# Recommender self-attention: the attend as 64x64 matmuls on four quarters of the array, with half of v moved between partition halves

## The chip, the cores and the metric

The kernel runs on one core of one Trainium2 chip. The metric is the time of one execution on the device in microseconds (us); lower is better. The core has a matrix engine (TensorE, PE in the profile; its weight loads are listed apart as PEld), three engines for elementwise work (ScalarE or ACT, VectorE or DVE, GpSimd or POOL), and a queue (SyncE, SP) that here only issues DMAs.

## The reference

The input x holds 2048 batches of 64 rows of 128 features, in 32-bit floats. Per batch the reference computes

```python
q = jnp.einsum('bmd,de->bme', x, Wq)
k = jnp.einsum('bmd,de->bme', x, Wk)
v = jnp.einsum('bmd,de->bme', x, Wv)
r = jnp.einsum('bmd,de->bme', x, Wr)
scores = jnp.einsum('bme,bne->bmn', q, k)
alphas = jax.nn.softmax(scores, axis=2)
new_e = jnp.einsum('bmn,bne->bme', alphas, v)
return jax.nn.relu(r + new_e)
```

The last product, alphas times v, is what this document calls the attend: one 64x64 matrix times one 64x128 matrix per batch.

## The kernel before

Two batches make 128 rows, which is one block; four blocks (T = 4, index t) make a quad, the unit of the pipeline. There are 256 quads. Within block t, batch b (0 or 1) lies on partitions 64b to 64b+63.

Every engine runs a loop over steps i, with eight steps unrolled (U = 8). In step i an engine works on several quads at once, each at another stage. On PE, step i holds in this order: `transpose_p` of quad i-3 (two transposes of normalised probabilities into `pt_ps`), `project_t` of quad i+1 (three matmuls of 512 columns into `t_ps`, x times Wq Wk^T), `product` of quad i (twelve matmuls of 384 columns into `prod`, which give scores, r and v together), and `attend` of quad i-3. The operands of `project_t` and `product` are split into two parts of type fp32r, while transposes and attend have plain fp32 operands.

ACT rounds t (L264), applies the relu (L302), copies r and v out of `prod` into the ring `ev` (L271, two per quad), copies the scores (L280), takes the exponentials (L286), and copies half of the transposed probabilities (L294). DVE does the residual of t (L337), the transposes of x in 32x32 pieces (L345), maxima, sums and inverses, the other half of the transposed probabilities (L367), and adds r to the attend (L375). POOL splits x, subtracts the maximum and normalises.

In the attend, block t is one matmul of the full array: the stationary operand is `diag_t`, a 128x128 matrix with the two batches' transposed probabilities on its diagonal and zeros elsewhere, and the moving operand is v of both batches, 128 columns. After `transpose_p`, `pt_ps` column group h (0 or 1) holds on partitions 64e to 64e+63 the transposed probabilities of block 2h+e, batch b in columns 64b to 64b+63. The diagonal form therefore needs four copies, two on ACT and two on DVE, each 64 partitions wide.

SP issues for every two quads one store of 512 KB and four loads of 128 KB. Order on each queue is program order; a wait blocks all that stands behind it on the same engine.

Of the kernel before, what the change touches and what calls it, by code (L numbers as in the profile page):

```python
# [6 lines left out]
def recommender_self_attention(  # L7
# [6 lines left out]
    out: bass.AP,  # L14
):


# [5 lines left out]
    ALU = mybir.AluOpType  # L23
# [14 lines left out]
    Q = P // S  # L38
    XT_RING, EV_RING = 4, 4

# [6 lines left out]
    with ExitStack() as ctx:  # L47
# [19 lines left out]
        mv_lo = sb("mv_lo", [P, 2, T, W3], fp32r)  # L67
        ev = sb("ev", [P, EV_RING, T, 2 * P])
        scores = sb("scores", [P, 2, T, M])
# [3 lines left out]
        row_sum = sb("row_sum", [P, 2, T, 1])  # L73
        row_inv = sb("row_inv", [P, 2, T, 1])
        p_norm = sb("p_norm", [P, 2, T, M])
        diag_t = sb("diag_t", [P, 2, T, P])
        y_pre = sb("y_pre", [P, 2, T, D])
        y_out = sb("y_out", [P, SLOTS, C * T, D])

        w_ps = ps("w_ps", [P, 512])  # L80
        t_ps = ps("t_ps", [P, 512])
        prod = ps("prod", [P, T, 512])
        pt_ps = ps("pt_ps", [P, 512])
        att_ps = ps("att_ps", [P, 512])

# [29 lines left out]
        pt_ready = sem("pt_ready")  # L115
        pt0_copied = sem("pt0_copied")
        pt1_copied = sem("pt1_copied")
        att_ready = sem("att_ready")
# [26 lines left out]
        def _(sp):  # L145
# [9 lines left out]
            def store(c, j, s):  # L155
                sp.wait_ge(y_ready, j + C)
                sp.dma_start(out_chunks[c], y_out[:, s]).then_inc(y_stored[s], 16)

            def reload(c, j, s):
                sp.wait_ge(xt_ready, j + C)  # L160
                load(c + SLOTS, s)

            def step(i, k, r):
                if r % C == 0:
                    j, kj, rj = at(i, k, r, -6)
                    if exists(j):
                        store(kj * SLOTS + rj // C, j, rj // C)
                    if exists(i) and exists(i + U):
                        reload(k * SLOTS + r // C, i, r // C)

            for c in range(SLOTS):
# [6 lines left out]
        def _(pe):  # L178
            pe.wait_ge(qk_loaded, 32)
            pe.wait_ge(ident_ready, 1)  # L180
            for n in range(2):
                last = pe.transpose(w_ps[:, n * P:(n + 1) * P], w_in[:, n, :], ident[:])
            last.then_inc(w_t_ready, 1)
# [13 lines left out]

            def product(j, r, pair):
                if pair == 0:
# [7 lines left out]
                for t in (2 * pair, 2 * pair + 1):  # L207
                    o = prod[:, t, 0:W3]
                    xh = xt_hi[:, r % XT_RING, t * P:(t + 1) * P]
                    xl = xt_lo[:, r % XT_RING, t * P:(t + 1) * P]  # L210
                    pe.matmul(o, xh, mv_hi[:, r % 2, t], start=True, stop=False)  # L211
                    pe.matmul(o, xh, mv_lo[:, r % 2, t], start=False, stop=False)  # L212
                    last = pe.matmul(o, xl, mv_hi[:, r % 2, t], start=False, stop=True)  # L213
                last.then_inc(prod_ready, 1)

            def transpose_p(j, r):
                pe.wait_ge(p_ready, j + 1)
                if past(j, 1):
                    pe.wait_ge(pt0_copied, j * 2)
                    pe.wait_ge(pt1_copied, j * 2)  # L220
                for h in range(2):
# [3 lines left out]

            def attend(j, r):
                pe.wait_ge(pt0_copied, j * 2 + 2)
                pe.wait_ge(pt1_copied, j * 2 + 2)
                if past(j, 1):
                    pe.wait_ge(y_added, j)  # L230
                for t in range(T):
                    last = pe.matmul(att_ps[:, t * D:(t + 1) * D], diag_t[:, r % 2, t],  # L232
                                     ev[:, r % EV_RING, t, P:2 * P], start=True, stop=True)
                last.then_inc(att_ready, 1)

            def step(i, k, r):
# [4 lines left out]
                if exists(i):  # L241
                    product(i, r, 0)
                    product(i, r, 1)
                if exists(i - 3):
# [5 lines left out]
        def _(act):  # L250
            for n, w in enumerate((Wr, Wv)):
                act.dma_start(w_in[:, 2 + n, :], w).then_inc(rv_loaded, 16)
            act.wait_ge(zeros_ready, 2)
            act.activation(probs[:, 0, 0, 0:1], diag_t[:, 0, 0, 0:1], ACT.Exp)
            act.wait_ge(w_t_ready, 1)
            act.copy(w_t[:].rearrange("p a b -> p (a b)"), w_ps[:, 0:2 * P]).then_inc(w_t_copied, 1)
            act.wait_ge(g_ready, 1)
# [9 lines left out]
            def copy_prod(j, r, pair):  # L267
                act.wait_ge(prod_ready, j * 2 + pair + 1)
                if pair == 0 and past(j, EV_RING):
                    act.wait_ge(y_added, j - EV_RING + 1)  # L270
                act.copy(ev[:, r % EV_RING, 2 * pair:2 * pair + 2],  # L271
                         prod[:, 2 * pair:2 * pair + 2, RC:W3]).then_inc(prod_copied, 1)

# [13 lines left out]

            def copy_pt(j, r):
                act.wait_ge(pt_ready, j + 1)
                if past(j, 2):  # L290
                    act.wait_ge(att_ready, j - 1)
                for b in range(2):
                    rows = slice(b * M, (b + 1) * M)
                    act.copy(diag_t[rows, r % 2, 0:T:2, rows],  # L294
                             pt_ps[0:M, 0:2 * P].rearrange("p (h c) -> p h c", h=2)[:, :, rows])\
                       .then_inc(pt0_copied, 1)

            def rectify(j, k, r):
                act.wait_ge(y_added, j + 1)
                if r % C == 0 and past(j, U):  # L300
                    act.wait_ge(y_stored[r // C], k * 16)
                act.activation(y_out[:, r // C, r % C * T:r % C * T + T], y_pre[:, r % 2],  # L302
                               ACT.Relu).then_inc(y_ready, 1)

            def step(i, k, r):
                if exists(i - 3):
                    copy_pt(i - 3, (r - 3) % U)
                if exists(i + 1):
# [13 lines left out]
        def _(dve):  # L322
# [38 lines left out]
            def copy_pt(j, r):  # L361
                dve.wait_ge(pt_ready, j + 1)
                if past(j, 2):
                    dve.wait_ge(att_ready, j - 1)
                for b in range(2):
                    rows = slice(b * M, (b + 1) * M)
                    dve.tensor_copy(diag_t[rows, r % 2, 1:T:2, rows],  # L367
                                    pt_ps[M:2 * M, 0:2 * P].rearrange("p (h c) -> p h c", h=2)[:, :, rows])\
                       .then_inc(pt1_copied, 1)

            def add_residual(j, r):
                dve.wait_ge(att_ready, j + 1)
                if past(j, 2):
                    dve.wait_ge(y_ready, j - 1)
                dve.tensor_tensor(y_pre[:, r % 2], att_ps[:].rearrange("p (t d) -> p t d", t=T),  # L375
                                  ev[:, r % EV_RING, :, 0:P], ALU.add).then_inc(y_added, 1)

# [17 lines left out]
        @block.gpsimd  # L395
        def _(pool):
            pool.memset(ident[:], 0.0).then_inc(zeros_ready, 1)
            pool.memset(diag_t[:], 0.0).then_inc(zeros_ready, 1)
            pool.wait_ge(zeros_ready, 2)
# [63 lines left out]
```

## Time and profile before

| | us |
|---|---|
| median of 3 runs | 1031.37 (1030.96 to 1031.81) |
| the profiled execution | 1030.67 |
| its span, first to last instruction | 1028.9 |
| PE busy | 1009.3 (98%) |
| ACT busy | 950.7 (92%) |
| DVE busy | 895.2 (87%) |
| POOL busy | 778.9 (76%) |

The span is measured from the first to the last instruction of the profiled execution; its own time lies 1.8 us above that. The granted TensorE clock is 0.999 of full speed. PE's busy time is the union of matmuls whose modelled ends overlap the next ones, so the distance between two starts says more than a duration.

### The profile page before, as it was taken

The page shows a single profiled execution, that of the slowest core. Times are in us where ns is not written, and L with a number is a line of the kernel's source. Part 1 is how long each engine was busy: PE and PEld are TensorE (multiplying, and loading weights), DVE is VectorE, ACT ScalarE, POOL GpSimd, SP SyncE. Part 2 cuts the span into 40 slices and gives each one's busy share as a digit, 9 for nine tenths or more (in the row PEclk, how much of TensorE's full clock was granted, in tenths as well). Part 3 has the DMA queues.
Part 4 walks back from the last instruction along what each step waited for, and adds up shares of the span by engine and source line. Part 5 has one row for each costly group of instructions (what it writes and reads, how often), then busy time and mean ns, then how long its engine had stood idle before and what let it go on. Part 6 is the DMA issues. An engine that isn't in the chain of part 4 may idle for free.

```text
span 1028.9 us, 27153 instructions
## 1 busy us (share of the span) xinstructions
PE 1009.3 (98%) x6404; PEld 971.5 (94%) x6404; DVE 895.2 (87%) x2053; ACT 950.7 (92%) x2308; POOL 778.9 (76%) x1031
## 2 busy tenths in 40 slices
PE   5999999999999999999999999999999999999996
PEld 4999999999999999999999999999999999999995
DVE  4888888888888888888888888888888888888886
ACT  3899999999999999999999999999999999999996
POOL 4777777777777777777777777777777777777773
PEclk9999999999999999999999999999999999999999
DMA  8567766766766676677667667766766776676642
GB/s 133 104 125 148 138 124 136 142 130 128 143 135 124 139 140 129 127 142 138 122 140 138 129 125 146 136 123 140 137 130 128 143 136 122 138 141 128 130 96 82
DMA packets 666193, 134.72 MB, mean 131 GB/s; under 512 B 534592, under 2 KB 666176, under 8 KB 666176
## 3 DMA queue, kind: packets, MB, share of 16 engines
q1 hardware_dynamic: 665888, 134.39, 66.1%
q10 hardware_dynamic: 288, 0.13, 0.0%
q8 instruction: 7, 0.11, 0.0%
q14 instruction: 10, 0.08, 0.0%
HBM read 67.37 MB, written 67.11 MB: 131 GB/s over the span
## 4 chain that ended last, share of the span: by engine, by line
PE 92%; issue 2%; DVE 2%; POOL 2%; ACT 2%; DMA 0%; POOLq 0%; SPq 0%; ACTq 0%; DVEq 0%
PE att_ps L232 21%; PE prod L213 17%; PE prod L211 16%; PE prod L212 16%; PE t_ps L194 6%; PE t_ps L195 5%; PE t_ps L196 5%; PE pt_ps L222 5%; POOL shifted L419 1%; DVE xt L345 1%; ACT mv_hi L264 1%; ACT diag_t L294 1%; DVE row_max L349 0%; POOL xt_lo L412 0%; DVE mv_lo L337 0%
## 5 line engine op out<-in xcount | busy, mean ns | idle before, releaser
L412 POOL TENSOR_TENSOR xt_lo<-xt,xt_hi 128x512 fp32r<-128x512 f32 x256 | 331.3, 1294 | 20.5
L213 PE MATMUL prod<-mv_hi,xt_lo 128*128 128x384 f32 x1024 | 346.8, 339 | 0.0
L211 PE MATMUL prod<-mv_hi,xt_hi 128*128 128x384 f32 x1024 | 345.6, 337 | 0.5 <-ACT scores L280 0.5
L212 PE MATMUL prod<-mv_lo,xt_hi 128*128 128x384 f32 x1024 | 344.4, 336 | 0.0
L419 POOL TENSOR_TENSOR shifted<-scores,row_max 128x256 f32<-128x256 f32 x256 | 157.0, 613 | 205.2 <-DVE row_max L349 205.0
L271 ACT COPY ev<-prod 128x512 f32<-128x512 f32 x512 | 298.3, 583 | 7.9 <-PE prod L213 1.7
L232 PE MATMUL att_ps<-ev,diag_t 128*128 128x128 f32 x2048 | 269.5, 274 | 3.3 <-DVE diag_t L367 2.3
L232 PEld LDWEIGHTS att_ps<-ev,diag_t 128*128 128x128 f32 x2048 | 264.6, 191 | 4.0 <-ACT diag_t L294 4.0
L375 DVE TENSOR_TENSOR y_pre<-att_ps,ev 128x512 f32<-128x512 f32 x256 | 176.8, 691 | 50.5 <-PE att_ps L232 43.3
L337 DVE TENSOR_TENSOR mv_lo<-t_ps,mv_hi 128x512 fp32r<-128x512 f32 x256 | 177.1, 692 | 37.2 <-ACT mv_hi L264 26.8
L211 PEld LDWEIGHTS prod<-mv_hi,xt_hi 128*128 128x128 f32 x1024 | 192.8, 188 | 12.9 <-issue 1.5
L212 PEld LDWEIGHTS prod<-mv_lo,xt_hi 128*128 128x128 f32 x1024 | 192.6, 188 | 11.1
L280 ACT COPY scores<-prod 64x256 f32<-64x256 f32 x512 | 187.6, 366 | 13.4 <-PE prod L213 1.8
L213 PEld LDWEIGHTS prod<-mv_hi,xt_lo 128*128 128x128 f32 x1024 | 192.4, 188 | 0.0
L345 DVE STREAM_TRANSPOSE xt<-x_in 128x512 f32<-128x512 f32 x256 | 179.5, 701 | 0.0
L367 DVE COPY diag_t<-pt_ps 64x128 f32<-64x128 f32 x512 | 150.6, 294 | 16.0 <-PE pt_ps L222 0.2
L302 ACT ACTIVATE y_out<-y_pre 128x512 f32<-128x512 f32 x256 | 162.6, 635 | 1.8 <-DVE y_pre L375 1.7
L264 ACT CAST mv_hi<-t_ps 128x512 fp32r<-128x512 f32 x256 | 150.3, 587 | 14.4 <-PE t_ps L196 8.4
L410 POOL CAST xt_hi<-xt 128x512 fp32r<-128x512 f32 x256 | 156.7, 612 | 8.5 <-DVE xt L345 8.5
L426 POOL TENSOR_TENSOR p_norm<-probs,row_inv 128x256 f32<-128x256 f32 x256 | 157.4, 615 | 7.3 <-DVE row_inv L359 7.3
L294 ACT COPY diag_t<-pt_ps 64x128 f32<-64x128 f32 x512 | 128.4, 251 | 9.1 <-PE pt_ps L222 1.0
L286 ACT ACTIVATE probs<-shifted 128x256 f32<-128x256 f32 x256 | 107.3, 419 | 24.1 <-POOL shifted L419 12.9
(29 smaller groups left out, 893.7 us busy)
## 6 DMA issues: line engine op xcount, KB each, us to landing
x_in<-in_r_x_dram SPq DMA_DIRECT2D x512, 128.0 KB, 3.3
out_dram<-y_out SPq DMA_DIRECT2D x128, 512.0 KB, 3.4
w_in<-in_L_rec_Wr_dram ACTq DMA_DIRECT2D x1, 64.0 KB, 2.1
w_in<-in_L_rec_Wq_dram SPq DMA_DIRECT2D x1, 64.0 KB, 2.3
w_in<-in_L_rec_Wv_dram ACTq DMA_DIRECT2D x1, 64.0 KB, 2.2
w_in<-in_L_rec_Wk_dram SPq DMA_DIRECT2D x1, 64.0 KB, 2.3
```

The source lines that it names most:

```text
L211: pe.matmul(o, xh, mv_hi[:, r % 2, t], start=True, stop=False)
L212: pe.matmul(o, xh, mv_lo[:, r % 2, t], start=False, stop=False)
L213: last = pe.matmul(o, xl, mv_hi[:, r % 2, t], start=False, stop=True)
L232: last = pe.matmul(att_ps[:, t * D:(t + 1) * D], diag_t[:, r % 2, t], ev[:, r % EV_RING, t, P:2 * P], start=True, stop=True)
L271: act.copy(ev[:, r % EV_RING, 2 * pair:2 * pair + 2], prod[:, 2 * pair:2 * pair + 2, RC:W3]).then_inc(prod_copied, 1)
L280: act.copy(scores[rows, r % 2], prod[rows, :, b * M:(b + 1) * M]).then_inc(scores_copied, 1)
L302: act.activation(y_out[:, r // C, r % C * T:r % C * T + T], y_pre[:, r % 2], ACT.Relu).then_inc(y_ready, 1)
L337: dve.tensor_tensor(mv_lo[:, r % 2, :, SC:SC + P], t_ps[:].rearrange("p (t c) -> p t c", t=T), mv_hi[:, r % 2, :, SC:SC + P], ALU.subtract ...
L345: dve.transpose(xt[:, r % 2], x_in[:, r // C, r % C * T * P:(r % C + 1) * T * P]).then_inc(xt_ready, 1)
L375: dve.tensor_tensor(y_pre[:, r % 2], att_ps[:].rearrange("p (t d) -> p t d", t=T), ev[:, r % EV_RING, :, 0:P], ALU.add).then_inc(y_added, 1)
L412: pool.tensor_tensor(xt_lo[:, r % XT_RING], xt[:, r % 2], xt_hi[:, r % XT_RING], ALU.subtract).then_inc(xt_lo_ready, 1)
L419: pool.tensor_tensor(shifted[:, r % 2], scores[:, r % 2], row_max[:, r % 2].broadcast_to([P, T, M]), ALU.subtract).then_inc(shift_ready, 1)
```

## The change

`attend` becomes eight matmuls per quad. Each has 64 rows of the array (half e, the contraction), 64 columns (half b, the output partitions), and 128 moving columns. For h = 0, 1 the order is (e,b) = (0,0), (1,1), (0,1), (1,0). Its stationary operand is a 64x64 piece of `p_t`, which is `pt_ps` copied in one DVE instruction; ACT's two copies and DVE's second one go. A matmul on row half e can only read v from partitions of half e. Where e and b differ, v of batch b lies on the other half, so SP issues after every odd quad two DMAs (`swap_v`) that copy those parts of two quads from `ev` into `v_swapped`. `ev` is laid out as [ring, r or v, e, h, d] and its ring grows from 4 to 8. `att_ps` takes two PSUM banks, one for each e; the bank comes from `w_ps`, whose start-up use moves to `pt_ps`. The waits of the attend move ahead of the last matmul of `product`, with one on the moved v added. `att_ready` now counts four per quad.

```diff
-            def attend(j, r):
-                pe.wait_ge(pt0_copied, j * 2 + 2)
-                pe.wait_ge(pt1_copied, j * 2 + 2)
+            def await_attend(j, k, r):
+                pe.wait_ge(pt_copied, j + 1)
+                pe.wait_ge(v_moved[r // C], k * 32 + 32)
                 if past(j, 1):
                     pe.wait_ge(y_added, j)
-                for t in range(T):
-                    last = pe.matmul(att_ps[:, t * D:(t + 1) * D], diag_t[:, r % 2, t],
-                                     ev[:, r % EV_RING, t, P:2 * P], start=True, stop=True)
-                last.then_inc(att_ready, 1)
+            def attend(j, r):
+                for h in range(2):
+                    for e, b in ((0, 0), (1, 1), (0, 1), (1, 0)):
+                        half = slice(e * M, (e + 1) * M)
+                        v = ev[half, r % EV_RING, 1, e, h] if e == b else v_swapped[half, r % EV_RING, h]
+                        last = pe.matmul(att_ps[b * M:(b + 1) * M, e, h * D:(h + 1) * D],
+                                         p_t[half, r % 2, h, b * M:(b + 1) * M], v, start=True, stop=True)
+                        if h == 1:
+                            last.then_inc(att_ready, 1)
...
+            def swap_v(j, r):
+                sp.wait_ge(prod_copied, j * 2 + 2)
+                quads = slice(r - 1, r + 1)
+                for e in range(2):
+                    sp.dma_start(v_swapped[e * M:(e + 1) * M, quads].rearrange("p c h d -> p c (h d)"),
+                                 ev[(1 - e) * M:(2 - e) * M, quads, 1, e].rearrange("p c h d -> p c (h d)"))\
+                      .then_inc(v_moved[r // C], 16)
...
-                for b in range(2):
-                    rows = slice(b * M, (b + 1) * M)
-                    dve.tensor_copy(diag_t[rows, r % 2, 1:T:2, rows],
-                                    pt_ps[M:2 * M, 0:2 * P].rearrange("p (h c) -> p h c", h=2)[:, :, rows])\
-                       .then_inc(pt1_copied, 1)
+                dve.tensor_copy(p_t[:, r % 2].rearrange("p h m -> p (h m)"), pt_ps[:, 0:2 * P]).then_inc(pt_copied, 1)
```

On PE, at the end of a step in the loop, before; after the last product come the attend and the next step's transposes:

```order
L213 MATMUL prod<-mv_hi,xt_lo 128x384
L211 MATMUL prod<-mv_hi,xt_hi 128x384
L212 MATMUL prod<-mv_lo,xt_hi 128x384
L213 MATMUL prod<-mv_hi,xt_lo 128x384
L232 MATMUL att_ps<-ev,diag_t 128x128 x4
L222 MATMUL pt_ps<-ident,p_norm 128x128 x2
```

The same place now:

```order
L231 MATMUL prod<-mv_hi,xt_lo 128x384
L227 MATMUL prod<-mv_hi,xt_hi 128x384
L228 MATMUL prod<-mv_lo,xt_hi 128x384
L231 MATMUL prod<-mv_hi,xt_lo 128x384
L255 MATMUL att_ps<-ev,p_t 64x128 x2
L255 MATMUL att_ps<-v_swapped,p_t 64x128 x2
L255 MATMUL att_ps<-ev,p_t 64x128 x2
L255 MATMUL att_ps<-v_swapped,p_t 64x128 x2
L239 MATMUL pt_ps<-ident,p_norm 128x128 x2
```

Nothing changes its place; four matmuls became eight of half the partitions.

On SP, in the loop, two quads before:

```order
L157 DMA out_dram<-y_out 128x8x128
L160 REGISTER_ALU
L152 ISA
L152 DMA x_in<-in_r_x_dram 32x32x32
L152 ISA
L152 DMA x_in<-in_r_x_dram 32x32x32
```

The end of the loads and what follows now:

```order
L155 DMA x_in<-in_r_x_dram 32x32x32
L170 ISA
L173 DMA v_swapped<-ev 64x2x256 x2
L160 ISA
L160 DMA out_dram<-y_out 128x8x128
L164 REGISTER_ALU
```

The two DMAs of `swap_v` stand between the loads and the next store, so that store and the loads behind it wait for the copies of `prod` too.

## Rows read from the trace of the kernel before

**Rows 1.** The page, busy us, share of the span, and instructions of each engine.

```profile
span 1028.9 us, 27153 instructions
PE 1009.3 (98%) x6404; PEld 971.5 (94%) x6404; DVE 895.2 (87%) x2053; ACT 950.7 (92%) x2308; POOL 778.9 (76%) x1031
```

**Rows 2.** The page, the chain that ended last, by engine and by line.

```profile
PE 92%; issue 2%; DVE 2%; POOL 2%; ACT 2%; DMA 0%; POOLq 0%; SPq 0%; ACTq 0%; DVEq 0%
PE att_ps L232 21%; PE prod L213 17%; PE prod L211 16%; PE prod L212 16%; PE t_ps L194 6%; PE t_ps L195 5%; PE t_ps L196 5%; PE pt_ps L222 5%; POOL shifted L419 1%; DVE xt L345 1%; ACT mv_hi L264 1%; ACT diag_t L294 1%; DVE row_max L349 0%; POOL xt_lo L412 0%; DVE mv_lo L337 0%
```

**Rows 3.** Groups of instructions: names, shapes, count, busy us, mean ns, idle before.

```profile
L232 PE MATMUL att_ps<-ev,diag_t 128*128 128x128 f32 x2048 | 269.5, 274 | 3.3 <-DVE diag_t L367 2.3 <-ACT diag_t L294 1.0
L232 PEld LDWEIGHTS att_ps<-ev,diag_t 128*128 128x128 f32 x2048 | 264.6, 191 | 4.0 <-ACT diag_t L294 4.0
...
L367 DVE COPY diag_t<-pt_ps 64x128 f32<-64x128 f32 x512 | 150.6, 294 | 16.0 <-PE pt_ps L222 0.2
...
L294 ACT COPY diag_t<-pt_ps 64x128 f32<-64x128 f32 x512 | 128.4, 251 | 9.1 <-PE pt_ps L222 1.0
...
L349 DVE TENSOR_REDUCE row_max<-scores 128x4 f32<-128x256 f32 x256 | 96.5, 377 | 0.0
```

**Rows 4.** Timeline of PE, two steps: start us, us, instruction; like rows merged.

```profile
499.59 0.48 PE L194 MATMUL t_ps<-xt_hi,g_hi 128*128 128x512 f32 x1
...
502.48 1.05 PE L232 MATMUL att_ps<-ev,diag_t 128*128 128x128 f32 x8
503.37 0.38 PE L222 MATMUL pt_ps<-ident,p_norm 128*128 128x128 f32 x2
503.50 0.48 PE L194 MATMUL t_ps<-xt_hi,g_hi 128*128 128x512 f32 x1
503.82 0.40 PE L195 MATMUL t_ps<-xt_hi,g_lo 128*128 128x512 f32 x1
504.05 0.39 PE L196 MATMUL t_ps<-xt_lo,g_hi 128*128 128x512 f32 x1
504.28 0.33 PE L211 MATMUL prod<-mv_hi,xt_hi 128*128 128x384 f32 x1
...
506.21 0.34 PE L213 MATMUL prod<-mv_hi,xt_lo 128*128 128x384 f32 x1
506.39 1.05 PE L232 MATMUL att_ps<-ev,diag_t 128*128 128x128 f32 x8
507.28 0.38 PE L222 MATMUL pt_ps<-ident,p_norm 128*128 128x128 f32 x2
507.42 0.48 PE L194 MATMUL t_ps<-xt_hi,g_hi 128*128 128x512 f32 x1
```

**Rows 5.** Timeline of ACT around the end of one of these steps.

```profile
505.44 0.63 ACT L302 ACTIVATE y_out<-y_pre 128x512 f32<-128x512 f32 x1
505.97 0.58 ACT L271 COPY ev<-prod 128x512 f32<-128x512 f32 x1
506.59 0.76 ACT L280 COPY scores<-prod 64x256 f32<-64x256 f32 x2
507.37 0.59 ACT L271 COPY ev<-prod 128x512 f32<-128x512 f32 x1
```

**Rows 6.** Timeline of SP's queue around the same time: the DMA issues.

```profile
506.23 0.41 SPq L157 DMA_DIRECT2D out_dram<-y_out  x1
506.90 1.75 SPq L152 DMA_DIRECT2D x_in<-in_r_x_dram  x2
```

**Rows 7.** DMA, 100 to 900 us: queue, packets, MB, share; issues, KB, us to landing.

```profile
q1 hardware_dynamic: 531062, 107.33, 67.9%
...
x_in<-in_r_x_dram SPq DMA_DIRECT2D x410, 128.0 KB, 3.3
out_dram<-y_out SPq DMA_DIRECT2D x102, 512.0 KB, 3.4
```

**Rows 8.** Waits, 100 to 900 us: who waited for whom, us in total, times, longest.

```profile
POOL shifted L419 <- DVE row_max L349: 163.4, 205, 1.1
DVE y_pre L375 <- PE att_ps L232: 34.7, 140, 0.3
DVE mv_lo L337 <- ACT mv_hi L264: 8.1, 38, 0.3
ACT probs L286 <- POOL shifted L419: 5.3, 27, 0.2
```

More of the change, by code:

```diff
@@ L38, in recommender_self_attention @@
     Q = P // S
-    XT_RING, EV_RING = 4, 4
+    XT_RING, EV_RING = 4, 8
     ROUND_A = 2
@@ L67, in recommender_self_attention @@
         mv_lo = sb("mv_lo", [P, 2, T, W3], fp32r)
-        ev = sb("ev", [P, EV_RING, T, 2 * P])
+        ev = sb("ev", [P, EV_RING, 2, 2, 2, D])
+        v_swapped = sb("v_swapped", [P, EV_RING, 2, D])
         scores = sb("scores", [P, 2, T, M])
@@ L74, in recommender_self_attention @@
         row_inv = sb("row_inv", [P, 2, T, 1])
+        warm = sb("warm", [P, 1])
         p_norm = sb("p_norm", [P, 2, T, M])
[L76 to L80, printed above, removed]
+        p_t = sb("p_t", [P, 2, 2, P])
+        y_pre = sb("y_pre", [P, 2, 2, 2 * D])
+        y_out = sb("y_out", [P, SLOTS, C, 2, 2, D])
         t_ps = ps("t_ps", [P, 512])
@@ L115, in recommender_self_attention @@
         pt_ready = sem("pt_ready")
-        pt0_copied = sem("pt0_copied")
-        pt1_copied = sem("pt1_copied")
+        pt_copied = sem("pt_copied")
+        v_moved = [sem(f"v_moved_{s}") for s in range(SLOTS)]
         att_ready = sem("att_ready")
@@ L156, in store @@
                 sp.wait_ge(y_ready, j + C)
-                sp.dma_start(out_chunks[c], y_out[:, s]).then_inc(y_stored[s], 16)
+                sp.dma_start(out_chunks[c], y_out[:, s].rearrange("p c h e d -> p (c h e) d"))\
+                  .then_inc(y_stored[s], 16)
             def reload(c, j, s):
@@ L169, in step @@
                         reload(k * SLOTS + r // C, i, r // C)
+                elif exists(i):
+                    swap_v(i, r)
             for c in range(SLOTS):
@@ L181, in _ @@
             for n in range(2):
-                last = pe.transpose(w_ps[:, n * P:(n + 1) * P], w_in[:, n, :], ident[:])
+                last = pe.transpose(pt_ps[:, n * P:(n + 1) * P], w_in[:, n, :], ident[:])
             last.then_inc(w_t_ready, 1)
@@ L196, in project_t, with product @@
                 pe.matmul(t_ps[:], g_hi[:], xl, start=False, stop=True).then_inc(t_ready, 1)
-            def product(j, r, pair):
+            def product(j, k, r, pair):
                 if pair == 0:
@@ L212, in product @@
                     pe.matmul(o, xh, mv_lo[:, r % 2, t], start=False, stop=False)
+                    if t == T - 1 and exists(j - 3):
+                        await_attend(*at(j, k, r, -3))
                     last = pe.matmul(o, xl, mv_hi[:, r % 2, t], start=False, stop=True)
@@ L241, in step @@
                 if exists(i):
-                    product(i, r, 0)
-                    product(i, r, 1)
+                    product(i, k, r, 0)
+                    product(i, k, r, 1)
+                elif exists(i - 3):
+                    await_attend(*at(i, k, r, -3))
                 if exists(i - 3):
@@ L252, in _ @@
                 act.dma_start(w_in[:, 2 + n, :], w).then_inc(rv_loaded, 16)
-            act.wait_ge(zeros_ready, 2)
-            act.activation(probs[:, 0, 0, 0:1], diag_t[:, 0, 0, 0:1], ACT.Exp)
+            act.wait_ge(zeros_ready, 1)
+            act.activation(probs[:, 0, 0, 0:1], warm[:], ACT.Exp)
             act.wait_ge(w_t_ready, 1)
-            act.copy(w_t[:].rearrange("p a b -> p (a b)"), w_ps[:, 0:2 * P]).then_inc(w_t_copied, 1)
+            act.copy(w_t[:].rearrange("p a b -> p (a b)"), pt_ps[:, 0:2 * P]).then_inc(w_t_copied, 1)
             act.wait_ge(g_ready, 1)
@@ L270, in copy_prod @@
                     act.wait_ge(y_added, j - EV_RING + 1)
-                act.copy(ev[:, r % EV_RING, 2 * pair:2 * pair + 2],
-                         prod[:, 2 * pair:2 * pair + 2, RC:W3]).then_inc(prod_copied, 1)
+                act.copy(ev[:, r % EV_RING, :, :, pair].rearrange("p v e d -> p e v d"),
+                         prod[:, 2 * pair:2 * pair + 2, RC:W3].rearrange("p e (v d) -> p e v d", v=2))\
+                   .then_inc(prod_copied, 1)
             def copy_scores(j, r):
```

31 lines of the change are left out of this document (10 added, 21 removed).

## The prediction

> **What bounds the kernel now.** I read the busy shares first, then the chain of work that ended last, then the timeline of two steps. The shares alone leave three candidates: PE 98%, ACT 92%, DVE 87% [rows 1]. The chain decides: 92% of it is PE, and the attend alone is 21% [rows 2]. The table of waits between 100 and 900 us has no row in which PE waits for anybody; the others wait for PE or for each other [rows 8]. So PE's own stream is the bound, and time freed on another engine is worth nothing while that holds.
>
> The timeline gives the size of the parts. Two steps run from 499.59 to 507.42, so one step (one quad) is 3.915 us, and 256 of them are 1002 us of the 1028.9; the rest, 27 us, is start and end. Within the step the attend runs from 502.48 to 503.37, 0.89 us; two transposes and the three projections from 503.37 to 504.28, 0.91 us; the twelve products from 504.28 to 506.39, 2.11 us [rows 4]. All of it is full: no row starts later than the one before it leaves room for.
>
> The attend needs a closer look. The source has 4 matmuls per quad, 1024 in all, and the profile shows 2048 matmuls and as many weight loads [rows 3]. Each fp32 matmul is therefore two load-and-stream pairs with the same output. Eight of these pairs in 0.89 us are 0.111 us each. Half of every stationary matrix is zeros.
>
> **The change part by part.** The base is the profiled execution, 1030.67 us: its span of 1028.9 and 1.8 around it. It is 0.7 us below the median of the runs shown, which I leave.
>
> *Work that goes from ACT and DVE.* ACT loses two copies of 251 ns per quad, 128 us in all; DVE trades two of 294 ns for one of 128x256, for which the nearest row is the maximum over 128x256, 377 ns [rows 3]. That is 0.5 and 0.2 us per quad less. Both engines stay below PE, so the value is zero on the path. ACT would then hold (950.7 - 128.4) / 256 = 3.2 us of work per quad and DVE (895.2 - 150.6 + 96.5) / 256 = 3.3 us, so a faster PE would not meet them until its step is about 3.3 us. The other copies (r and v into `ev`, the relu, the residual add) keep their element counts; their strides are new and cost nothing that I can name, and 0.6 us of slack per quad covers a few tens of ns.
>
> *The moved v.* SP issues two DMAs more per two quads, 256 KB. The loads and stores take 67.9% of the DMA engines' time for 107.33 MB in 800 us [rows 7]; the swap adds 33.5 MB to 134 over the kernel, a quarter of the bytes and 5% of the packets, so the share goes to between 71% and 85%. Is it in time? The last copy into `ev` of the quad whose products ran 504.28 to 506.39 ends at 507.37 + 0.59 = 507.96 [rows 4, 5]. The wait for the earlier quad of the pair stands before the last product matmul two steps later, at 506.21 + 2 x 3.915 = 514.04. That is 6.1 us for an issue and a landing that takes 3.3 to 3.4 us for the present DMAs [rows 7]. It fits with 2.7 us to spare. Without this cover every us of lateness would cost 1 us per two quads, 128 us in all.
>
> *What SP is moved past.* The store that was issued at 506.23, right after the relu, now stands behind the swap and so behind 507.96; the loads, at 0.88 us per issue (1.75 for two), come after it [rows 5, 6]. Two swaps, one store and four loads are at most 2 x 0.88 + 0.41 + 4 x 0.88 = 5.7 us of issue in 7.8. The x that they load is not transposed for another five steps, and the slot of `y_out` is reused eight quads later. Zero.
>
> *The waits on PE.* Those of the attend now stand in front of the last product. Queued behind them are that matmul, the attend, and ACT's copies, which wait for `prod_ready`. The DVE copy follows the transposes early in the step; the last add of the residual is over 2.5 us earlier. All have been met when PE arrives, as no row of PE waits shows today [rows 8]. Zero; I find no later candidate.
>
> *The attend itself* is then the whole sum. It has 8 matmuls, in 16 pairs, each with 128 moving columns as now, so a stream takes 0.111 us as before, if the time of a stream is set by its columns. The trace has no row with a quarter of the array, so I bound it from both sides.
> At best four streams always run together: 16 / 4 x 0.111 = 0.44 us, a gain of 0.45. At worst none do: 16 x 0.111 = 1.78 us, a loss of 0.89. What decides is the order of the streams. The two halves of one fp32 matmul use the same quarter, one directly after the other, so the second cannot stream until the first is through. If streams leave the queue in program order, the next matmul, though on a free quarter, waits with it. Then the second half of one matmul overlaps the first half of the next, and nothing else: 8 matmuls advance by one stream each, plus one, 9 x 0.111 = 1.00 us against 0.89. Loss 0.11. I take this value, because in the rows every start follows the one before by one full stream; the single exception is the first projection, 0.13 us after two transposes that should need 0.22, and it makes its successor late by as much (0.32 instead of 0.23) [rows 4], so it was recorded early and did not run early.
> The page "TensorE: Matmul & The Clock Gate" of the Trainium skill (Part 3) says the same of the queue: only weight loads are pulled ahead, matmuls start and end in program order. The starts in the rows agree.
>
> *Two changes of shape per quad*, from the whole array to quarters and back. Today the load of the next weights runs beside the current stream. If the array has to be empty first, each change costs between 0 and the time from a stream's end to its modelled end, 0.274 - 0.111 = 0.163 us [rows 3, 4]. At the return a full-width load that isn't hidden costs its excess over the spacing, 0.191 - 0.111 = 0.08 us; on the way in, with a load of half the columns, I put 0.03. I take 0.11 for both, toward the low end, and keep 0 to 0.33 for the range.
> The page "TensorEngine Tiling (Array Packing)" of the skill (Tiling Modes) states that changing the tiling mode drains TensorE. No row here shows a change of mode; by that rule the sum leans to the upper bound.
>
> **The sum.** 0.11 + 0.11 = 0.22 us per quad, 256 times: 56 us. 1030.67 + 56 = 1087 us. With the bounds of the change of shape, 1059 to 1143.
>
> **The rivals.**
>
> *B, the quarters really run four at a time.* This would need a stream to wait at its own quarter and let the next one past. For it: the array is divided so that the four matmuls of one h touch different quarters, consecutive ones differ in row half, and the outputs of the two row halves go to different banks. Against it: the two halves of each matmul follow each other. It gives 4 x 0.111 = 0.44 us, a gain of 0.445 per quad, less 0 to 0.33 for the changes of shape: 917 us without them, 945 with 0.11, 1001 with 0.33. PE's step would be 3.47 to 3.8, above the 3.3 of DVE, so PE still sets it.
> The same page on tiling states that tiles run loads and matmuls in parallel, which is this rival; its up-to-fourfold speedup would give the 917.
>
> *D, the weight loads decide.* Eight loads of 128 columns fit in 0.89 us today and I can't tell from the rows whether load or stream sets 0.111 us. If loads go one after another and take time by their columns, 16 loads of 64 columns are 16 x 0.055 = 0.89 us: no change, and with 0 to 0.11 for the shapes 1031 to 1059.
>
> *C, the quarters do not overlap at all.* 16 pairs one after another, 1.78 us, 0.89 more per quad: 1030.67 + 228 = 1258 us, 1287 with the changes of shape. It decides if the second stream of a neighbour has to wait for the first, for which the start-to-start distances of the matmuls speak.
>
> *The swap comes late.* From 6.1 us on, PE would wait before the last product; 1 us of lateness is 128 us. With 3.4 us for landings today and a share below 85% I give it no chance of its own.
>
> **How the numbers follow.** Case A (pairs overlap, 1059 to 1143) 0.38; B (917 to 1001) 0.35; D (1031 to 1059) 0.17; C (1258 and up) 0.10. The likeliest is A, so 1087. Cases of both signs carry weight: A's own range is 1059 to 1143. For eight times in ten I leave out C and the lowest part of B (below 935, some 0.08): 935 to 1143. Faster by more than 0.2%, the least that a measurement of this kernel can tell: B and a little of D, where lighter ACT and DVE remove the last waits, 0.38. Within 0.2%: the part of D without a cost of shape, 0.06. Slower: the rest, 0.56.
>
> **What would show each step.** In the timeline of PE the distance from the first attend to the first transpose: 1.0 us plus some 0.1 in A, 0.45 to 0.75 in B, 0.9 in D, 1.8 in C. The starts of the sixteen streams: a pair together every 0.11 us in A, bunches of four in B. The distance from the last product to the first attend, 0.18 now, shows the cost of the change of shape. A row of PE waiting for the DMA of `v_swapped` would show the swap late. The copies of the transposed p should be one DVE row of about 0.38 us, ACT busy about 822 us, and the landing of the swap below 5 us. The prediction is wrong if the streams of different quarters pass each other in the queue, or if a half-size tile streams at another rate.

## The result, and the profile after

The changed kernel takes 990.57 us (990.06 to 990.89, 4 runs) against 1031.4 us before: a ratio of 0.9604, with a 95% interval of 0.9587 to 0.962. It is 4% faster. The granted clock was 0.999 in the profiled execution before and 0.995 in this one; executions of the kernel before at a clock of 0.995 took 1032.2 to 1032.8 us, so the clock has no part in the gain. The prediction said 1087 us, slower; its range of 935 to 1143 holds the time, its forecast and its likeliest case are wrong.

The page of the changed kernel: busy shares of a span of 988.7 us, then the chain that ended last, by engine and by line.

```profile
PE 969.8 (98%) x8452; PEld 825.5 (83%) x8452; DVE 824.4 (83%) x1797; ACT 837.0 (85%) x1796; POOL 778.9 (79%) x1031
...
PE 97%; DVE 1%; POOL 1%; DMA 0%; ACT 0%; issue 0%; SPq 0%; POOLq 0%; DVEq 0%; ACTq 0%
PE prod L231 18%; PE prod L227 18%; PE prod L228 18%; PE att_ps L255 15%; PE pt_ps L239 9%; PE t_ps L212 6%; PE t_ps L210 6%; PE t_ps L211 6%; POOL xt_lo L424 0%; DMA w_in<-in_L_rec_Wk_dram 0%; DMA v_swapped<-ev 0%; DVE xt L360 0%; POOL xt_hi L422 0%; ACT ev L297 0%; DVE mv_lo L344 0%
```

PE is still the bound, with 97% of the chain. Its attend fell from 21% to 15%, but the transposes that follow it rose from 5% to 9% [rows 2]: a part of what was won went to them.

The timeline of PE over one step of the changed kernel, beside [rows 4] of before (start us, us, instruction):

```profile
501.87 0.34 PE L231 MATMUL prod<-mv_hi,xt_lo 128*128 128x384 f32 x1
502.13 0.33 PE L255 MATMUL att_ps<-ev,p_t 64*64 64x128 f32 x2
502.15 0.33 PE L255 MATMUL att_ps<-v_swapped,p_t 64*64 64x128 f32 x2
502.29 0.28 PE L255 MATMUL att_ps<-ev,p_t 64*64 64x128 f32 x2
502.31 0.28 PE L255 MATMUL att_ps<-v_swapped,p_t 64*64 64x128 f32 x2
502.40 0.28 PE L255 MATMUL att_ps<-ev,p_t 64*64 64x128 f32 x2
502.42 0.28 PE L255 MATMUL att_ps<-v_swapped,p_t 64*64 64x128 f32 x2
502.51 0.28 PE L255 MATMUL att_ps<-ev,p_t 64*64 64x128 f32 x2
502.53 0.28 PE L255 MATMUL att_ps<-v_swapped,p_t 64*64 64x128 f32 x2
502.73 0.44 PE L239 MATMUL pt_ps<-ident,p_norm 128*128 128x128 f32 x2
502.93 0.47 PE L210 MATMUL t_ps<-xt_hi,g_hi 128*128 128x512 f32 x1
...
505.89 0.33 PE L255 MATMUL att_ps<-ev,p_t 64*64 64x128 f32 x2
```

From 502.13 to 505.89 a step is 3.76 us; before it was 3.915. The difference, 0.155 us, times 256 is 40 us, nearly all of the 40.8 that were gained.

Two things are to be read here. First, the sixteen streams start four at a time, at 502.13, 502.29, 502.40 and 502.51: two that read `ev` and two that read `v_swapped` in each round. In program order the first four streams are two fp32 matmuls that both read `ev`, each with its two halves. So the second halves, at 502.29, were overtaken by streams of `v_swapped` at 502.15 that stand behind them: a stream waits at its own quarter while those for other quarters go on. What is said ahead of the prediction, that order on each queue is program order, does not hold for PE's streams when their quarters differ.

Second, what stands around the rounds. The first attend starts 0.26 us after the last product, where 0.175 was usual: 0.085 more. The first round takes 0.16 instead of 0.11: 0.05. From the last round to the transposes it is 0.22 instead of 0.11: 0.11. From there to the first projection 0.20 instead of the 0.13 of [rows 4]: 0.07. Together 0.315 us per quad, against the 0.89 - 0.44 = 0.45 that four rounds save. The net of 0.135 is near the 0.155 of the step; starts are read to 0.01 us, so the rest stays open.

The weight loads of the kernel before where its attend begins (its last product streams from 502.30, the attend from 502.48), those of the changed kernel at the same place, and the waits of the latter's PEld over the whole run:

```profile
502.30 1.03 PEld L232 LDWEIGHTS att_ps<-ev,diag_t 128*128 128x128 f32 x8
```

```profile
501.69 0.19 PEld L231 LDWEIGHTS prod<-mv_hi,xt_lo 128*128 128x128 f32 x1
502.13 0.14 PEld L255 LDWEIGHTS att_ps<-ev,p_t 64*64 64x64 f32 x2 [0.25 <-issue]
502.15 0.14 PEld L255 LDWEIGHTS att_ps<-v_swapped,p_t 64*64 64x64 f32 x2
502.19 0.14 PEld L255 LDWEIGHTS att_ps<-ev,p_t 64*64 64x64 f32 x2
```

```profile
PEld att_ps L255 <- issue: 63.2, 253, 0.3
PEld pt_ps L239 <- issue: 43.4, 252, 0.2
```

Before, the first load of the attend began together with the last product's stream. Now the loads pause for 0.25 us before the attend and 0.17 before the transposes (63.2 / 253 and 43.4 / 252), and no wait on another engine is named. Four loads begin within 0.02 us, and one of them takes 0.133 us in the mean where a full-width load of the product takes 0.188: weight loads do not line up one after another across quarters.

The rest went nearly as the prediction said. The wait of PE on the swap, the swap's landing, and the DVE copy of p in the changed kernel:

```profile
PE att_ps L255 <- DMA v_swapped<-ev: 1.0, 1, 1.0
```

```profile
v_swapped<-ev SPq DMA_DIRECT2D x256, 128.0 KB, 2.4
```

```profile
503.55 0.41 DVE L380 COPY p_t<-pt_ps 128x256 f32<-128x256 f32 x1
```

### The profile page after: what moved, and what is told of

The parts are those of the page before. It is cut to its first block, busy times and chain, and to the rows that moved or that the text cites. A ratio compares the mean times of both kernels' runs of the same rounds, so it can differ in the third digit from the quotient of the medians.

```text
span 988.7 us, 30537 instructions
## 1 busy us (share of the span) xinstructions
PE 969.8 (98%) x8452; PEld 825.5 (83%) x8452; DVE 824.4 (83%) x1797; ACT 837.0 (85%) x1796; POOL 778.9 (79%) x1031
## 4 chain that ended last, share of the span: by engine, by line
PE 97%; DVE 1%; POOL 1%; DMA 0%; ACT 0%; issue 0%; SPq 0%; POOLq 0%; DVEq 0%; ACTq 0%
PE prod L231 18%; PE prod L227 18%; PE prod L228 18%; PE att_ps L255 15%; PE pt_ps L239 9%; PE t_ps L212 6%; PE t_ps L210 6%; PE t_ps L211 6%; POOL xt_lo L424 0%; DMA w_in<-in_L_rec_Wk_dram 0%; DMA v_swapped<-ev 0%; DVE xt L360 0%; POOL xt_hi L422 0%; ACT ev L297 0%; DVE mv_lo L344 0%
## 5 line engine op out<-in xcount | busy, mean ns | idle before, releaser
L255 PE MATMUL att_ps<-ev,p_t 64*64 64x128 f32 x2048 | 168.4, 283 | 2.4 <-DVE p_t L380 1.4
L255 PE MATMUL att_ps<-v_swapped,p_t 64*64 64x128 f32 x2048 | 168.3, 283 | 0.0
L255 PEld LDWEIGHTS att_ps<-ev,p_t 64*64 64x64 f32 x2048 | 106.1, 133 | 66.5 <-issue 63.2
L210 PE MATMUL t_ps<-xt_hi,g_hi 128*128 128x512 f32 x256 | 122.5, 478 | 5.9 <-POOL xt_lo L424 4.5
L239 PE MATMUL pt_ps<-ident,p_norm 128*128 128x128 f32 x512 | 112.0, 301 | 1.0 <-POOL p_norm L438 1.0
```

What stands on the lines that cost most here:

```text
L210: pe.matmul(t_ps[:], g_hi[:], xh, start=True, stop=False)
L239: last = pe.transpose(pt_ps[:, h * P:(h + 1) * P], p_norm[:, r % 2, 2 * h:2 * h + 2].rearrange("p a b -> p (a b)"), ident[:])
L255: last = pe.matmul(att_ps[b * M:(b + 1) * M, e, h * D:(h + 1) * D], p_t[half, r % 2, h, b * M:(b + 1) * M], v, start=True, stop=True)
```

## The experiments

All ratios are to the kernel before, run on the same chip. Four theories stand against each other. Q: the time of the attend is set by the number of streams on one quarter. R: by the number of streams as a whole. S: each pair of changes of the array's shape costs PE some 0.3 us. And on the other side, the lighter ACT and DVE or the DMAs have a part in it.

### Two quarters instead of four

```diff
-                    for e, b in ((0, 0), (1, 1), (0, 1), (1, 0)):
+                    for e, b in ((0, 0), (1, 1)):
```

with the counts of `att_ready` halved and `att_ps` zeroed at the start. The kernel leaves out the attend of one batch in every block.

> The changed kernel with half of the attend left out: only the quarters (e,b) = (0,0) and (1,1) are used, four matmuls (eight streams) per quad instead of eight (sixteen); the other blocks of the output get no attend. Theory Q (a stream waits at its own quarter while streams for other quarters pass it, so the time is set by the streams of one quarter): each used quarter still gets four streams, 4 x 0.11 us, so nothing is saved: 990 us, within 5 us. Rival R (the engine has a rate for streams as a whole, 16 in 0.44 us, whichever quarter they use): half of 0.44 us per quad goes, 256 x 0.22 = 56 us, so 934 us.

987.04 us, ratio 0.9569 (0.9553 to 0.9585). Half of the attend gone saves 3.5 us, or 0.014 us per quad. That is what the `v_swapped` rows above lag behind the `ev` rows (0.02 us as printed, 0.013 in the trace). Q holds; R's 934 is out.

### The same two quarters with each matmul twice

```diff
-                    for e, b in ((0, 0), (1, 1)):
+                    for n, (e, b) in enumerate(((0, 0), (1, 1)) * 2):
```

Again one batch in every block gets no attend.

> As the run with two quarters, but each of its four matmuls issued twice, so again sixteen streams per quad, all on the quarters (0,0) and (1,1); the attend of the other blocks is left out. Theory Q (time by the streams of one quarter): eight rounds instead of four, 256 x 0.44 = 113 us more than the 987 of the run with four matmuls, 1100 us. Rival R (time by the number of streams, whichever quarter): as many as in the changed kernel, 990 us.

1099.47 us, ratio 1.066. Its timeline of PE:

```profile
506.61 0.34 PE L231 MATMUL prod<-mv_hi,xt_lo 128*128 128x384 f32 x1
506.88 1.09 PE L255 MATMUL att_ps<-ev,p_t 64*64 64x128 f32 x16
507.90 0.44 PE L239 MATMUL pt_ps<-ident,p_norm 128*128 128x128 f32 x2
```

Sixteen streams again, but the attend lasts from 506.88 to 507.90, 1.02 us, where it was 0.60 on four quarters. Against the run above it is 112.4 us more, 0.439 per quad, four rounds of 0.110. Within a quarter streams are strictly one after another, and across quarters they cost nothing but the lag. Q is shown from both sides.

### The whole attend twice

```diff
-                for h in range(2):
+                for n in range(4):
+                    h = n % 2
```

with the updates of `att_ready` on the last four.

> The changed kernel with all eight attend matmuls of a quad issued twice in a row, the second time into the same place. The timeline shows 0.11 us per round of four streams (four rounds) and some 0.3 us per quad around them. Theory S (the 0.3 us belong to the two changes of shape): only the rounds are added, 4 x 0.11 = 0.44 us per quad, 113 us, so 1103 us. Rival (the 0.3 us belong to the attend's matmuls themselves, such as the semaphore updates or the issue of sixteen pairs): 0.74 us per quad, 189 us, so 1180 us. The semaphore updates stay at four, so of those only the issue is doubled.

1103.46 us, ratio 1.0699 (1.0682 to 1.0717). 112.9 us more, 0.441 per quad: eight more matmuls cost four rounds and nothing else. The 0.3 us do not grow with the matmuls.

### Both matmuls of a quarter one behind the other

```diff
-                for h in range(2):
-                    for e, b in ((0, 0), (1, 1), (0, 1), (1, 0)):
+                for e, b in ((0, 0), (1, 1), (0, 1), (1, 0)):
+                    for h in range(2):
```

> The changed kernel with the same eight matmuls in another program order: both matmuls (four streams) of a quarter stand one behind the other, then the next quarter. Theory Q with free passing: any order gives four rounds of four, 990 us, within 5 us. Theory Q with one place to wait at each quarter: the third stream of a quarter blocks the queue until the second has started, so each quarter starts two streams (0.22 us) after the one before; the attend's streams take 3 x 0.22 + 0.44 = 1.1 us instead of 0.44, 169 us more, 1160 us.

995.32 us, ratio 0.965 (0.9634 to 0.9666). Now four streams for one quarter stand at the head of the queue. The timeline of PE in this kernel:

```profile
504.29 0.33 PE L255 MATMUL att_ps<-ev,p_t 64*64 64x128 f32 x2
504.32 0.33 PE L255 MATMUL att_ps<-v_swapped,p_t 64*64 64x128 f32 x2
504.45 0.28 PE L255 MATMUL att_ps<-ev,p_t 64*64 64x128 f32 x2
504.48 0.28 PE L255 MATMUL att_ps<-v_swapped,p_t 64*64 64x128 f32 x2
```

Still rounds of four. Only the lag within a round is longer: from its first to its fourth start 0.04 instead of 0.02 us, in every round of the trace. The 4.8 us more are 0.019 per quad, which is this difference once. A single waiting place per quarter would have given 1160. In this order the first stream of the last quarter stands thirteenth, and it starts in the first round: it passed three waiting streams at each of three quarters, nine in all. How many can be passed is not settled by this. That the lag follows the program order speaks against the streams having been put into rounds before they reach the engine; no run tests that by itself.

### The attend in two pieces

```diff
                 if exists(i):
                     product(i, k, r, 0)
+                if exists(i - 3):
+                    attend(i - 3, (r - 3) % U, 0)
+                if exists(i):
                     product(i, k, r, 1)
                 if exists(i - 3):
-                    attend(i - 3, (r - 3) % U)
+                    attend(i - 3, (r - 3) % U, 1)
```

The attend's waits now stand ahead of the last matmul of the product's first half.

> The changed kernel with the attend of a quad cut in two: the four matmuls of h = 0 go between the two pairs of product matmuls, those of h = 1 stay at the end. Same matmuls, but four changes of shape per quad instead of two. Theory S (each pair of changes costs some 0.30 us: 0.09 before the first attend, 0.05 for its unhidden load, 0.09 after the last and 0.07 for the next unhidden load): 256 x 0.30 = 76 us more, 1067 us. Rival (the cost is not one of changing shape): 990 us.

1088.28 us, ratio 1.055 (1.0533 to 1.0568): 97.7 us more than the changed kernel, 0.382 us per quad for one more pair of changes. The new place in its timeline, between the two halves of the product:

```profile
503.64 0.34 PE L231 MATMUL prod<-mv_hi,xt_lo 128*128 128x384 f32 x1
503.91 0.33 PE L255 MATMUL att_ps<-ev,p_t 64*64 64x128 f32 x2
503.92 0.33 PE L255 MATMUL att_ps<-v_swapped,p_t 64*64 64x128 f32 x2
504.07 0.28 PE L255 MATMUL att_ps<-ev,p_t 64*64 64x128 f32 x2
504.08 0.28 PE L255 MATMUL att_ps<-v_swapped,p_t 64*64 64x128 f32 x2
504.29 0.44 PE L227 MATMUL prod<-mv_hi,xt_hi 128*128 128x384 f32 x1
504.57 0.34 PE L228 MATMUL prod<-mv_lo,xt_hi 128*128 128x384 f32 x1
```

0.09 going in, 0.05 in the first round, 0.11 going out and 0.10 behind the first product: 0.35 of the 0.38. S is shown, but at 97.7 us instead of the 76 expected. Behind a change a product loses 0.10 where the projection behind the transposes loses 0.07, which is 8 us of it, and the way out costs 0.11 where 0.09 was put, 5 us more; the rest does not stand out in these rows.

### Without the moved v

```diff
-                        v = ev[half, r % EV_RING, 1, e, h] if e == b else v_swapped[half, r % EV_RING, h]
+                        v = ev[half, r % EV_RING, 1, e, h]
```

with `swap_v` and PE's wait for it gone. Two of the quarters then use the v of another batch.

> The changed kernel without the two swap DMAs per two quads and without PE's wait for them; the quarters (0,1) and (1,0) read the v that lies on their own partitions, which is another batch's. Theory (the swap lands before it is wanted and its traffic hinders nothing): 990 us, within 2 us. Rival (the DMA share of 0.83, up from 0.68, or the later loads and stores cost something): 5 to 20 us less.

990.34 us, ratio 0.9597 (0.9581 to 0.9613). The swap costs nothing, 33.5 MB and all.

### The kernel before without ACT's copies

```diff
-                if exists(i - 3):
-                    copy_pt(i - 3, (r - 3) % U)
                 if exists(i + 1):
                     round_t(i + 1, (r + 1) % U)
```

in ACT's step, with PE's waits on `pt0_copied` gone. Half of the blocks get no attend, as half of `diag_t` stays zero; PE's work is the same.

> The kernel before without ACT's two copies of transposed p per quad (half of diag_t stays zero, so blocks 0 and 2 of each quad get no attend); PE's and DVE's work is unchanged. Theory (freed ACT time is worth nothing while PE is the bound): 1031 us, within 2 us. Rival (part of the gain of the change came from lighter ACT and DVE): up to the 40 us of the whole change, 991 us.

1030.35 us, ratio 0.9986 (0.9977 to 0.9996). 0.5 us per quad taken from ACT are worth 1.3 us in all, less than the 3.2 between the fastest and the slowest of the ten executions. DVE's saving was not taken by itself; with 97% of the changed kernel's chain on PE, I read the gain as PE's.

### Two attends at a time

If a pair of changes costs over 0.3 us, two quads should share one. `attend` runs after every second step for two quads, `att_ps` holds both in its 512 columns, `y_pre` grows to four places and the relu moves one step later:

```diff
-                if exists(i - 3):
+                if exists(i - 3) and r % 2 == 0:
                     attend(i - 3, (r - 3) % U)
...
-                if exists(i - 3):
+                if exists(i - 3) and r % 2 == 0:
+                    add_residual(i - 4, (r - 4) % U)
                     add_residual(i - 3, (r - 3) % U)
```

> The changed kernel with the attends of two quads (an even and the following odd one) issued together after the product of every second step, into two column halves of att_ps; the residual adds of both follow, relu one step later, y_pre ring 4. Same matmuls, half as many changes of shape. Theory S (changes of shape cost 0.30 us per pair by the timeline of the changed kernel, 0.38 by the split attend): saves half of that per quad, 256 x 0.15 to 0.19 = 38 to 49 us, so 942 to 952 us. Rival (the gain is lost because PE then waits for two residual adds in a row or for ACT): the step stays at 3.76 us in the mean, 985 to 995 us, with rows of PE waiting for DVE or ACT.

988.61 us, ratio 0.9582 (0.9566 to 0.9598). 2 us, where 38 to 49 were due: the rival's 985 to 995 held. The table of waits names one that the changed kernel did not have:

```profile
PEld pt_ps L239 <- POOL p_norm L440: 34.7, 101, 2.3
```

DVE's two adds in a row (1.29 us in its timeline) put off its sums, and with them `p_norm`.

### One add per step

```diff
-                if exists(i - 3) and r % 2 == 0:
+                if exists(i - 4):
                     add_residual(i - 4, (r - 4) % U)
-                    add_residual(i - 3, (r - 3) % U)
```

> The paired attends again, but with one residual add at the end of every step (of quad i-4) instead of two in every second step. In the paired kernel DVE's two adds in a row (1.29 us) pushed its copy, sums and inverses back, and PE's transposes of the next step waited for p_norm. Theory S with that cause: the shape cost saved now shows, 256 x 0.15 to 0.19 = 38 to 49 us less than the changed kernel, 942 to 952 us, and PE no longer waits for POOL's p_norm. Rival (the alternation of a short and a long step of PE is itself what loses the gain, since ACT and DVE need about 3.2 us in each and PE's short step has 3.0): no more than a third of the gain, 975 to 990 us.

986.73 us, ratio 0.9562 (0.9546 to 0.9578). Of the wait for `p_norm` 7.6 us are left, but the time is only 2 us better: my expectation failed and the rival's held. PE in its step without an attend in front, then ACT's score copies at that place:

```profile
500.54 0.44 PE L239 MATMUL pt_ps<-ident,p_norm 128*128 128x128 f32 x2
...
501.28 0.40 PE L212 MATMUL t_ps<-xt_lo,g_hi 128*128 128x512 f32 x1
501.64 0.41 PE L227 MATMUL prod<-mv_hi,xt_hi 128*128 128x384 f32 x1
501.89 0.33 PE L228 MATMUL prod<-mv_lo,xt_hi 128*128 128x384 f32 x1
```

```profile
500.74 0.76 ACT L308 COPY scores<-prod 64x256 f32<-64x256 f32 x2 [0.29 <-PE prod L231]
```

The product may overwrite `prod` only when the scores are out, at 501.50. After an attend PE comes there 1 us later and never notices. In the step without one, it comes at 501.51 (0.23 after 501.28) and starts at 501.64; the next follows after 0.25 instead of 0.18. Some 0.2 us per two quads of what was saved is lost here, by timeline; that is 26 us.

### The score copies side by side

One of ACT's two score copies goes to DVE, in the paired kernel and, as a control, in the changed one. ACT's second copy into `ev` now waits for DVE's score copy:

```diff
-                for b in range(2):
-                    rows = slice(b * M, (b + 1) * M)
-                    act.copy(scores[rows, r % 2], prod[rows, :, b * M:(b + 1) * M]).then_inc(scores_copied, 1)
+                act.copy(scores[0:M, r % 2], prod[0:M, :, 0:M]).then_inc(scores_copied, 1)
...
+                dve.tensor_copy(scores[M:2 * M, r % 2], prod[M:2 * M, :, M:2 * M]).then_inc(scores1_copied, 1)
```

> The paired attends with spread adds, and the second of the two score copies (partitions 64 to 127) moved from ACT to DVE, so that both run side by side. In the spread kernel the step without an attend ends with PE idle until ACT's two score copies (0.76 us in a row) are through: product starts 501.64 where 501.51 would do, and its second matmul follows after 0.25 instead of 0.18. Theory (these 0.2 us per two quads are what ate half of the saved changes of shape): 128 x 0.20 = 26 us less than the 986.7 of the spread kernel, 961 us. Rival (the loss is spread over other waits, or DVE's added copy of some 0.37 us delays something else): 980 to 995 us.

> The changed kernel with the same one edit, the second score copy on DVE. Control: here the attend at the end of every step covers ACT's copies, PE waits for neither. Theory: no gain, 988 to 993 us. Rival (PE's starts are already held back a little by ACT's copies although no wait row says so): 5 to 20 us less.

Paired: 973.65 us, ratio 0.9436 (0.9421 to 0.9452). Control: 990.42 us, ratio 0.9599 (0.9583 to 0.9615), no gain, as expected. So the cover that the attend of every step gave to ACT's copies was real, and its loss was a part of what pairing paid. 13 of the expected 26 us came, which neither the theory (961) nor the rival (980 to 995) had. DVE's copy stands behind its maximum and ends at 502.21, and PE starts at 502.36, again late. The copy on DVE, PE around it, and the chain of this kernel that ended last, by engine:

```profile
501.78 0.43 DVE L370 COPY scores<-prod 64x256 f32<-64x256 f32 x1
```

```profile
502.04 0.40 PE L213 MATMUL t_ps<-xt_lo,g_hi 128*128 128x512 f32 x1
502.36 0.41 PE L229 MATMUL prod<-mv_hi,xt_hi 128*128 128x384 f32 x1
502.61 0.33 PE L230 MATMUL prod<-mv_lo,xt_hi 128*128 128x384 f32 x1
```

```profile
DVE 34%; POOL 29%; issue 19%; ACT 10%; PE 3%; DVEq 3%; POOLq 0%; ACTq 0%; DMA 0%; SPq 0%
```

The two starts are late by 0.09 and 0.07 us, 0.16 per two quads or 20 us. Of the 38 to 49 us that half of the changes cost, pairing has brought 17 so far; this is about what is missing at the low end. The chain points at why more does not come from PE's side: PE had 94% of it in the kernel with spread adds and has 3% here. DVE and POOL set the pace now.

### That copy one place earlier

```diff
+                if exists(i):
+                    copy_scores(i, r)
                 if exists(i - 1):
                     maximum(i - 1, (r - 1) % U)
-                if exists(i):
-                    copy_scores(i, r)
```

> The kernel with paired attends and split score copies, with DVE's score copy one place earlier, ahead of the maximum (0.38 us) of the quad before. In the last run that copy ended at 502.21 and PE's product of the next step, due at 502.27, started at 502.36 with the second matmul late as well. Theory (the start of the product in the short step hangs on this copy): what is left between the period of 7.39 us per two quads and the 7.22 that the halved changes of shape allow comes back in part, 5 to 20 us less than 973.7, so 954 to 968 us. Rival (DVE now blocks on the product in the long step, and the maximum, POOL's shift and p_norm come later, so that the transposes wait): 973 to 990 us.

1058.48 us, ratio 1.0267 (1.0249 to 1.0284): worse than before the change, by far more than either side expected. Two waits that grew, the chain that ended last, and DVE and POOL over one quad:

```profile
ACT probs L316 <- POOL shifted L444: 145.0, 256, 1.4
PE pt_ps L241 <- POOL p_norm L451: 79.3, 129, 1.9
```

```profile
DVE 37%; issue 29%; POOL 16%; ACT 12%; DVEq 3%; PE 1%; POOLq 1%; ACTq 1%; DMA 0%; SPq 0%
```

```profile
502.03 0.42 DVE L379 TENSOR_REDUCE row_sum<-probs 128x4 f32<-128x256 f32 x1 [0.34 <-ACT probs L316]
503.93 0.43 DVE L370 COPY scores<-prod 64x256 f32<-64x256 f32 x1
504.39 0.42 DVE L375 TENSOR_REDUCE row_max<-scores 128x4 f32<-128x256 f32 x1
504.89 0.61 POOL L444 TENSOR_TENSOR shifted<-scores,row_max 128x256 f32<-128x256 f32 x1 [0.92 <-DVE row_max L375]
```

PE has 1% of the chain. What closes is a loop of the other three engines: DVE's sums of one quad, its other work up to the maximum, POOL's shift, ACT's exponentials, and DVE's sums of the next quad, each waiting for the one before. The score copy now stands inside it. From the start of the sums to the end of the maximum it is 2.78 us (502.03 to 504.81), where it was 2.16 in the run above (503.24 to 505.40). The shift and the exponentials follow, and the next sums start at 505.99. Over the run the loop takes 4.0 us per quad in the median; the period before was 3.7, and 0.3 x 256 is 77 of the 84.8 us that the time grew. PE then waits for `p_norm` at 129 transposes, 79.3 us where it was 3.3. The rival had it right that the maximum and all behind it come later and the transposes wait, and put the price too low; that DVE blocks on the product, its reason, does not show: that wait is 2.5 us in the whole run.

The best version measured is the one with paired attends, spread adds and split score copies: 973.65 us, 1.7% below the changed kernel and 5.6% below the one before.

## Why the prediction was wrong

*What bounds the kernel* was right, and stayed right: PE, whose step alone carries the 40 us.

*ACT, DVE, the swap, SP, the waits on PE, each at zero* held. The copy took 0.41 us (0.38 expected), the DMA share rose from 0.68 to 0.84 between 100 and 900 us (0.71 to 0.85 expected), the swap landed in 2.4 us with a single wait of 1.0 us, for the last swap of the run, and without it the time is the same. ACT was busy 837.0 us where 822 were expected, which costs nothing here. I had not looked ahead to what a shorter PE step would uncover; in this change nothing, in the paired versions a great deal.

*The attend itself* is the step that failed. I let the streams leave the queue in program order and got 9 x 0.111 us, a loss of 0.11. They pass each other: four rounds, 0.44 us, a gain of 0.45 per quad. From the first attend to the transposes it is 0.60 us, where my case A had 1.0 and some 0.1. The runs with two quarters show it (987.0 and 1099.5 us). My ground was that in the rows of before every start follows the one before by a full stream; but there all streams use the whole array, so these rows could not tell a queue that blocks from one that does not. I took a silence for evidence. The page "TensorE: Matmul & The Clock Gate" of the Trainium skill (Part 3) has matmuls start in program order; this trace shows otherwise where their quarters differ: streams of `v_swapped` start at 502.15, ahead of two streams of `ev` that stand before them in the queue and start at 502.29.

*The two changes of shape* are the term that was mis-sized: 0.11 us taken, 0 to 0.33 kept for the range, 0.315 by the timeline and 0.38 for an extra pair in the middle of the product. On both sides the first load isn't hidden (0.05 and 0.07, together 0.12), and on both sides a gap comes on top (0.085 and 0.11, together 0.195), which I take for the array's emptying. My 0.11 was the loads alone, 0.03 and 0.08; the emptying stood at nothing in the sum and was kept for the range. That the upper bound of 0.33 came near the value is luck, since it held the emptying without the loads. The page "TensorEngine Tiling (Array Packing)" of the Trainium skill (Tiling Modes) says that a change of mode drains TensorE; the 0.25 us pause of the loads before the attend agrees.

With rival B's four rounds and 0.315 for the shapes the sum is 1030.67 - 256 x (0.445 - 0.315) = 997 us, 0.7% above the measured time. B was given 0.35 against 0.38 for A. The two misses had opposite signs: the attend was put 0.555 us per quad too high, the shapes 0.205 too low, so the second hid a part of the first. With B and my own 0.11 the forecast would have been 945 us, off the other way. The range holds the time because it reached over B, not because its middle was right.

*The rivals*: C (no overlap, 1258) and D (loads decide) are out. The loads of four quarters start within 0.02 us, and doubling all matmuls cost only their rounds.

Not tried: the placing of the attend's waits ahead of the last product, against waits at its start; DVE's lighter copies, the ring of eight and the new layout of `ev` by themselves.

## What to carry to other kernels

Matmuls on different quarters of the array run together even when each is two streams on the same quarter, so count the streams of the fullest quarter, times one stream. Then add over 0.3 us (0.315 to 0.38 here) for every trip from the full array to quarters and back. Four of these matmuls save 0.22 us and are not worth a trip of their own; eight save 0.45, and sixteen in one trip 0.89. And before making the bound engine's step shorter or uneven, ask which copy its longest idle-free stretch was hiding, and how near the loop over the other engines already is: in the fastest version here PE's share of the chain was down to 3%.

## What the runs showed of the hardware

- Streams for different quarters overtake each other, past at least three that wait at each busy quarter, nine in all (995.3 us in quarter order against 990.6).
- A round of four costs what one full-array stream costs, 0.110 us, and the fourth starts 0.02 us after the first, 0.04 in quarter order.
- A change of shape stops the weight loads: 0.25 us before the quarters, 0.17 before the full array, and the next stream is late again by 0.05 to 0.10 us.
- A swap between partition halves inside SBUF, two DMAs of 128 KB per two quads, lands in 2.4 us each at a DMA share of 0.84 and slows nothing (990.3 us without it, 990.6 with it).
